# Attention scores for two heads at once: row halves of TensorE, one correction a unit, and the keys' decay moved into the exponential

### What does this kernel compute?

```python
latent_kv = (k + v) @ W_down_kv
k_rec, v_rec = latent_kv @ W_up_k, latent_kv @ W_up_v
scores = einsum('bhqd,bhkd->bhqk', qh, kh) * scale        # also clipped
decay = exp(-0.01 * 0.01 * abs(idx[:, None] - idx[None, :]))
attn = softmax(scores * decay, axis=-1)
out = einsum('bhqk,bhkd->bhqd', attn, vh)                 # then @ Wo
```

### Which lines change?

Unit n is now two heads with one tile of keys (`unit`): per group of four heads the tiles 0 to 3 in turn, and in each the two couples of heads. ROW_STEP 8 puts a head's products on 64 rows (six of eight used, times 8 numbers), an even head on rows 0 to 63 and an odd one on rows 64 to 127; the columns of Wq and Wk are ordered for it. The two score matmuls of a unit contract 64 rows each, in the two halves of the array, into two banks; one signal follows the second. Only queries are folded, by exp(-r q). The keys' factor exp(r k) is one number for each row of scores, and becomes the scale column of the exponential (key_fold). The correction of a unit is one instruction over both banks, 2 x (tile + 1) x 128 elements. The copy of the heads goes from ScalarE to VectorE. Outputs of two units (a duo) are four instructions of 512 queries, two units behind; `shared` comes free by duos. GpSimd's division has nine steps for a batch, the additions of ln_b move into the gathers of the expert stage (AGAIN_AT), the divisions of batches 2 and 3 among the first 16 gathers. `parts` is doubled, `stacked` halved. Statistics and projections stand at other units. In the branch that doesn't run here the reads of queries and keys follow the new order.

```diff
 UNITS = 2 * PAIRS
-QUADS = UNITS // GROUP
+DUOS = UNITS // 2
+DUO_SLOTS = 4
...
-TURN_AFTER = 4 * GROUP + 1
-HALVES = ((0, 3), (1, 2))
+OUTPUTS_AFTER, HEADS_AFTER, TURN_AFTER, NORMAL_AFTER = 4, 11, 13, 15
...
 PRODUCTS = [(0, 0), (0, 1), (1, 0), (0, 2), (2, 0), (1, 1)]
-ROW_STEP = 12
+ROW_STEP = 8
+HEAD_ROWS = HD * ROW_STEP
+COUPLES = HEADS // 2
...
+STACKED = len(PRODUCTS) * 16
...
         shared = sb("shared", [P, 8192])
-        probs_fast = shared[:].rearrange("p (q g n) -> p q g n", q=2, g=GROUP)
+        probs_fast = shared[:].rearrange("p (q c h n) -> p q c h n", q=DUO_SLOTS, c=2, h=2)
...
-        parts = sb("parts", [P, 2, PARTS, S], bf16)
+        parts = sb("parts", [P, 2, 2, PARTS, S], bf16)
...
-        stacked = sb("stacked", [P, 2, 2, HEADS, S], bf16)
-        q_rows, k_rows = stacked[:, 0], stacked[:, 1]
-        stacked_words = stacked[:].rearrange("p a b h s -> p a b (h s)").bitcast(fp32)
+        stacked = sb("stacked", [P, 2, 2, COUPLES, S], bf16)
+        stacked_words = stacked[:].rearrange("p b a j s -> p b (a j s)").bitcast(fp32)
...
-        STATS_AT = (44, 52, 75, 82)
-        PROJECT_GROUPS = (8, 9, 11)
-        PROJECT_AT = [TURN_AFTER + 2 * GROUP * group + 4 for group in PROJECT_GROUPS] + [UNITS + 3 * GROUP + 1]
+        STATS_AT = (54, 64, 75, 93)
+        PROJECT_GROUPS = (9, 11, 13)
+        PROJECT_AT = [TURN_AFTER + 2 * GROUP * group + 4 for group in PROJECT_GROUPS + (GROUPS - 1,)]
         MULTIPLY_AT = [n + 2 for n in PROJECT_AT]
...
+        def unit(n):
+            duo, couple = divmod(n, 2)
+            return duo // QT, duo % QT, couple
...
+        AGAIN_AT = (14, 18, 22, 26)
...
-            for side in range(2):
-                nc.gpsimd.memset(stacked_words[:, side, 0, :], 0.0).then_inc(rows_clear, 1)
+            nc.gpsimd.memset(stacked_words[:, 0, :], 0.0).then_inc(rows_clear, 1)
...
             def split_step(b, step):
...
+                    nc.gpsimd.tensor_tensor(folded[:], qT_sb[:, wide], fold_sb[:, RIGHT, :], ALU.mult).then_inc(pool_step, 1)
...
+                elif step == 5:
+                    pool.wait_ge(qk_ready, 2 * b + 2)
+                    if b >= 2:
+                        pool.wait_ge(rows_in[KEYS][b % 2], STACKED * (b // 2))
+                    nc.gpsimd.tensor_copy(keys[:, 0, :], kT_sb[:, wide]).then_inc(parts_ready[KEYS], 1)
...
+                if i in AGAIN_AT:
+                    shift_again(AGAIN_AT.index(i))
...
-                pool.wait_ge(x_back, 16)
                 for u in range(2):
                     pool.wait_ge(y_out[u], 16 * (Y_PAIRS // 2))
...
-                for n in range(each):
-                    gather(0, n)
-                    if n % 2:
-                        shift_again(n // 2)
-                for n in range(each):
-                    gather(1, n)
+                for b in range(2):
+                    for n in range(each):
+                        gather(b, n)
+                        if splits:
+                            split_step(2 + b, n)
                     if splits:
-                        split_step(2, n)
-                if splits:
-                    split_step(2, 8)
-                    split_step(2, 9)
+                        split_step(2 + b, each)
                 for n in range(each):
                     gather(2, n)
                     combine_step_of(n // 4, n % 4)
                 pool.wait_ge(xb_step, B + 1)
                 for n in range(each):
                     gather(3, n)
-                    if splits:
-                        split_step(3, n)
-                take_root(0)
-                if splits:
-                    split_step(3, 8)
-                    split_step(3, 9)
-                take_root(1)
-                for at in range(4):
-                    combine_step_of(2, at)
+                    if n < 4:
+                        root_step_of(0, n)
+                    else:
+                        combine_step_of(2, n - 4)
+                root_step_of(0, 4)
                 finish_rest(0)
-                for at in range(4):
-                    combine_step_of(3, at)
-                finish_rest(1)
-                take_root(2)
-                take_root(3)
-                finish_rest(2)
-                finish_rest(3)
+                combine(3)
+                for b in range(1, B):
+                    take_root(b)
+                    finish_rest(b)
...
+            def stack_rows(b, kind):
+                for part in range(PARTS):
+                    sp.wait_ge(parts_ready[kind], b * PARTS + part + 1)
+                    for n, product in enumerate(PRODUCTS):
+                        if product[kind == KEYS] == part:
+                            sp.dma_start(stacked[n::ROW_STEP, b % 2, kind, :, :],
+                                         parts[:, b % 2, kind, part, :]).then_inc(rows_in[kind][b % 2], 16)
...
+            stack_rows(0, RIGHT)
+            stack_rows(0, KEYS)
...
-                        sp.wait_ge(fast_scores, 2 * (b - 1) * UNITS // B)
-                    stack_rows(b)
+                        sp.wait_ge(fast_scores, (b - 1) * UNITS // B)
+                    stack_rows(b, RIGHT)
+                    stack_rows(b, KEYS)
...
                 def scores(n):
-                    group, half, g = n // (2 * GROUP), n // GROUP % 2, n % GROUP
-                    b, h = divmod(group * GROUP + g, HEADS)
+                    group, tile, couple = unit(n)
+                    b, pair = divmod(2 * group + couple, COUPLES)
                     if n % (UNITS // B) == 0:
-                        pe.wait_ge(rows_in[b % 2], (b // 2 + 1) * len(PRODUCTS) * 2 * 16)
+                        for kind in (RIGHT, KEYS):
+                            pe.wait_ge(rows_in[kind][b % 2], (b // 2 + 1) * STACKED)
                     if n >= SCORE_SLOTS:
                         pe.wait_ge(fast_probs, n - SCORE_SLOTS + 1)
                     elif n == 1:
                         pe.wait_ge(xT_read, WORK)
-                    for k in range(2):
-                        keys = HALVES[half][k] * P
-                        nc.tensor.matmul(ps[:, score_bank(n) + k, :], k_rows[:, b % 2, h, keys:keys + P],
-                                         q_rows[:, b % 2, h, :], start=True, stop=True).then_inc(fast_scores, 1)
-
-                def outputs(quad, chunk):
-                    k, side = divmod(chunk, 2)
-                    queries = slice(side * S // 2, (side + 1) * S // 2)
-                    group, half = divmod(quad, 2)
-                    tile = HALVES[half][k]
-                    first_tile, last_tile = (half, k) == (0, 0), (half, k) == (1, 1)
-                    if chunk == 0:
-                        pe.wait_ge(fast_probs, (quad + 1) * GROUP)
-                    if first_tile and side == 0:
+                    for head in range(2):
+                        rows = slice(head * HEAD_ROWS, (head + 1) * HEAD_ROWS)
+                        last = nc.tensor.matmul(ps[:, score_bank(n) + head, :], stacked[rows, b % 2, KEYS, pair, tile * P:(tile + 1) * P],
+                                                stacked[rows, b % 2, RIGHT, pair, :], start=True, stop=True)
+                    last.then_inc(fast_scores, 1)
+                def outputs(duo):
+                    group, tile, _ = unit(2 * duo)
+                    pe.wait_ge(fast_probs, 2 * (duo + 1))
+                    if tile == 0:
                         if group:
                             pe.wait_ge(fast_heads, group)
                         else:
...
                             pe.wait_ge(out_clear, 1)
                     for g in range(GROUP):
                         b, h = divmod(group * GROUP + g, HEADS)
-                        last = nc.tensor.matmul(ps[32 * g:32 * g + VW, OUT_BANK, queries], v_sb[:, b * QT + tile, h, :],
-                                                probs_fast[:, quad % 2, g, k * S + queries.start:k * S + queries.stop],
-                                                start=first_tile and side == 0,
-                                                stop=last_tile and side == 1, skip_group_check=True)
-                    if chunk == 3:
-                        last.then_inc(fast_used, 1)
+                        last = nc.tensor.matmul(ps[32 * g:32 * g + VW, OUT_BANK, :], v_sb[:, b * QT + tile, h, :],
+                                                probs_fast[:, duo % DUO_SLOTS, g // 2, g % 2, :],
+                                                start=tile == 0, stop=tile == QT - 1, skip_group_check=True)
+                    last.then_inc(fast_used, 1)
                 def turn(group):
                     pe.wait_ge(fast_heads, group + 1)
...
                 narrow(WORK - 2)
                 scores(1)
                 narrow(WORK - 1)
-                for n in range(UNITS + 5 * GROUP):
+                for n in range(UNITS + 4 * GROUP):
                     if 2 <= n < UNITS:
                         scores(n)
```

(57 more changed lines are left out.)

140 lines of the change are left out of this document (76 added, 64 removed).

### What did one profiled run look like?

The page is one execution under the profiler, slowest core; times in us unless marked ns, Lnnn a source line. Parts: engine busy times, 40 slices in busy tenths (PEclk is TensorE's granted clock), DMA queues, the critical chain, the costliest instruction groups (busy, mean ns, idle before and its releaser), DMA issues.

```text
span 288.5 us, 6083 instructions
## 1 busy us (share of the span) xinstructions
PE 247.6 (86%) x2161; PEld 140.0 (49%) x2185; DVE 219.6 (76%) x558; ACT 202.6 (70%) x351; POOL 183.3 (64%) x192
## 2 busy tenths in 40 slices
PE   0794567989999999978999998999989889999983
PEld 0572144879999999942323332223323332332332
DVE  2828986877786777777788889898899668868841
ACT  2546527445666555687998997899979787978950
POOL 9397917655445556958999999999999993000000
PEclk9998669999999999999999999999999999999996
DMA  6993411342222223115311441113300101000001
GB/s 214 455 403 118 152 38 45 109 156 61 73 74 65 73 76 71 40 48 172 103 36 30 133 142 31 30 27 117 123 2 0 40 0 40 0 2 36 2 0 43
DMA packets 14067, 24.40 MB, mean 85 GB/s; under 512 B 2241, under 2 KB 11105, under 8 KB 13649
## 3 DMA queue, kind: packets, MB, share of 16 engines
q1 hardware_dynamic: 11424, 19.05, 18.5%
q0 software_dynamic: 2272, 4.66, 6.4%
q10 hardware_dynamic: 336, 0.25, 0.3%
HBM read 13.01 MB, written 4.65 MB: 61 GB/s over the span
## 4 chain that ended last, share of the span: by engine, by line
PE 63%; DVE 16%; ACT 9%; issue 6%; DMA 3%; another core or an unknown queue 1%; POOL 0%; DVEq 0%; ACTq 0%
PE ps L671 16%; PE ps L652 14%; PE ps L596 11%; PE ps L607 11%; ACT shared L865 8%; DVE ps L1090 4%; PE ps L685 3%; PE ps L516 2%; DVE shared L981 2%; DMA wvl<-w_router 2%; PE ps L585 2%; PE ps L634 1%; DMA shared<-xn_scr,source_i 1%; DVE panels L1076 1%
## 5 line engine op out<-in xcount | busy, mean ns | idle before, releaser
L865 ACT ACTIVATE shared<-ps 128x1024 f32<-128x1024 f32 x128 | 123.8, 1033 | 14.2 <-DVE ps L1090 11.1
L1090 DVE TENSOR_TENSOR ps<-ps,mend_sb 128x128 f32<-128x128 f32 (+3 forms) x256 | 112.6, 495 | 23.5 <-PE ps L652 17.5
L652 PE MATMUL ps<-stacked 128*128 128x512 bf16 x232 | 69.6, 382 | 12.5 <-ACT shared L865 8.6
L671 PE MATMUL ps<-shared,v_sb 128*9 128x256 f32 x1024 | 72.7, 381 | 0.1
L826 ACT ACTIVATE shared<-ps,shared 128x128 f32<-128x128 f32 x156 | 44.4, 369 | 31.5 <-PE ps L596 29.6
L318 POOL DMA_INDIRECT shared<-xn_scr,source_i x39 | 40.9, 1049 | 36.9 <-PE ps L585 28.4
L1001 DVE COPY shared<-panels 128x1156 f32 x39 | 36.9, 947 | 14.7 <-issue 14.7
L652 PEld LDWEIGHTS ps<-stacked 128*128 128x128 bf16 x256 | 17.3, 97 | 53.7 <-ACT shared L865 32.5
L596 PE MATMUL ps<-shared 128*128 128x128 f32 x312 | 41.4, 276 | 1.3 <-DVE shared L1045 0.7
L607 PE MATMUL ps<-shared 128*128 128x128 f32 x312 | 41.3, 275 | 0.3 <-issue 0.3
L671 PEld LDWEIGHTS ps<-shared,v_sb 128*9 128x9 f32 x1024 | 18.7, 89 | 46.8 <-issue 36.1
(11 more groups left out here) (148 smaller groups left out, 246.1 us busy)
## 6 DMA issues: line engine op xcount, KB each, us to landing
stacked<-parts SPq DMA_DIRECT2D x48, 128.0 KB
panels<-weights SPq DMA_DIRECT2D x1, 4624.0 KB, 17.9
y_scr<-y_rows SPq DMA_DIRECT2D x19, 128.0 KB
x_sb<-x_tiles SPq DMA_DIRECT2D x4, 256.0 KB, 4.9
xn_scr<-x_sb SPq DMA_DIRECT2D x1, 1024.0 KB, 8.9
xnT<-x_tiles SPq DMA_DIRECT2D x1, 1024.0 KB
out<-panels SPq DMA_DIRECT2D x4, 256.0 KB, 2.1
shared<-xn_scr,source_i POOLq DMA_INDIRECT x39
```

What stands on the lines that cost most here:

```text
L652: nc.tensor.matmul(ps[:, score_bank(n) + k, :], k_rows[:, b % 2, h, keys:keys + P], q_rows[:, b % 2, h, :], start=True, stop=True).then_in ...
L671: last = nc.tensor.matmul(ps[32 * g:32 * g + VW, OUT_BANK, queries], v_sb[:, b * QT + tile, h, :], probs_fast[:, quad % 2, g, k * S + quer ...
L865: nc.scalar.activation(probs_fast[:, quad % 2, g, :].rearrange("p (k q) -> p k q", k=2), ps[:, score_bank(n):score_bank(n) + 2, :], ACT.Ex ...
L1090: last = nc.vector.tensor_tensor(scores, scores, mend_sb[:, S - reach:], ALU.mult)
```

### How fast was the old version?

| | before |
|---|---|
| median of 3 runs | 288.74 us (288.53 to 289.74) |
| the profiled execution | 290.41 us, span of its instructions 288.5 us |
| busy: PE, DVE, ACT, POOL | 247.6, 219.6, 202.6, 183.3 us |
| mean granted clock of TensorE | 0.967 of full speed |
| first, last exponential of attention | start at 125.6, 276.8 us |
| transfers stacked<-parts | 48 of 128 KB; the first 12 sent within 11.2 us |
| 1 MB transfer xn_scr<-x_sb | 8.9 us from issue to landing |
| read of the input once more (L452) | sent at 54.3 us |
| clearing of `stacked` (L265, L277) | 2 x 3.5 and 2 x 3.5 us on GpSimd |

### What was expected?

TensorE's order was taken to bound a quiet group, 8.87 us before, and a loop over score slots after, 8.25. 16 groups gave -9.9 and the tail -0.9, so -10.8 us: median 277.9, range 272 to 284.

### Faster or slower?

Faster: a run takes 3.8% less time than it did.

The changed kernel takes 277.73 us, median of 4 runs (277.27 to 278.62), against 288.63 us for the kernel before on the same chip (4 runs, 288.05 to 289.74): ratio 0.9622, 95% interval 0.9583 to 0.9661. The forecast was 277.9 (272 to 284). The profiled execution took 278.62 us with a span of 276.8, against 290.41 and 288.5: 11.7 us of span less; the medians lie 10.9 us apart. Some executions of any kernel here are slower as a whole; ratios leave them out, and so need not be the ratio of the two medians.

The account below looks back on a forecast made before the run.

Parts of the forecast that it names:

- Score products: TensorE in attention: a unit's two 64-row matmuls run at once, keeping it 0.32 us instead of 0.54, ended after 0.38.
- Corrections and heads' copy: VectorE in attention: one correction a unit takes 0.43, 0.70, 0.96 or 1.23 us by tile; heads' copy 0.68.
- The scale column: ScalarE: the exponential's scale read from SBUF costs 0.10 us, so 1.13 each, 1.02 apart, 8.2 a group.
- a column hidden in the overlap: Rival: neighbouring exponentials hide the scale column's cost; group 8.05 us, 3.2 us less, 274.7; chance 0.20.
- What bounds a group after: Attention: two hops of four units through three score slots, 4.19 + 4.06 = 8.25 us a group, gaining 9.9 us.
- Disturbances "I leave": Attention: the 10.3 us where statistics, projection and fill disturb the rhythm were taken to stay the same.
- Start "costed at nothing": GpSimd: dropping the folding of the keys and half of the clearing gains nothing, as neither stands before anybody.
- Tail: After the last exponential: one lump of outputs, 0.98 us, instead of 4 chunks, 1.92; heads' copy 0.1 more; gain 0.9.
- GpSimd's and SyncE's moved work: Four additions among the expert stage's gathers, each making the next 0.3 us late, and SyncE's 48 transfers: costed at nothing.
- serial halves: Rival: a unit's two score products run one after the other; group 9.13 us, 292.0, slower; chance 0.09.
- grown disturbances: Rival: longer corrections and heads' copy leave VectorE less room for statistics; four batches at 1 us more, 282; chance 0.08.
- the lower clock: Rival: less busy TensorE drops to 1.2 GHz for a quarter of the groups, 19 us, 297; chance 0.03.

Follow-up runs that it names:

- The run with one half: Changed kernel, but both score products of a unit read rows 0 to 63, so they share one half of the array: 290.43 us, one run.
- The later turning: Changed kernel with TensorE's turning of the heads behind the product of unit 8g + 15 instead of 8g + 13: 276.31 us, median of 4.
- all three edits: Changed kernel with statistics at units 56, 64, 80, 96, turning two products later, keys folded on GpSimd without scale column: 275.04 us, then 275.75 in a second measurement.

### Why was the prediction right?

The time was 0.2 us off and the mechanism held, score products in two halves at once and TensorE no longer the full engine; the terms did not all.

- **Score products**: right. 0.32 kept and 0.38 to the end were forecast, 0.31 to 0.32 and 0.39 measured, from the column groups of the kernel before. The run with one half gives the price of being wrong: 0.84 us a group.
- **Corrections and heads' copy**: right in their durations. But the gain of joining corrections is 0.06 us a group, since neighbours overlap; it was not a term of the sum.
- **The scale column**: right. 0.10 forecast, 1.12 against 1.02 us measured on the instruction, 1.00 against 0.90 to 0.92 in the spacing of neighbours where none waits, 0.14 to 0.17 on the group. The forecast's rival, a column hidden in the overlap, fell. The Trainium skill ("ScalarE: Activation LUTs", What ACT_TABLE_LOAD costs) has 93 ns for a pointer operand; the trace agrees, with 0.09 to 0.10.
- **"What bounds a group after"**: mis-sized, and the place was wrong. Two hops of four units, 4.19 + 4.06 = 8.25, were forecast; 8.38 was measured, so 16 x 0.49 = 7.8 us instead of 9.9. The failed step is that I closed a loop over exponential, product, lump, product and correction, and left the turning (0.44 in my list, 0.59 kept as it stands now) outside every hop. It stands between two products whose wait is already the last one. The later turning took 0.20 off a group and shows this.
- **Disturbances "I leave"**: mis-sized by 2.2 us, the other way. They fell from 10.3 to 8.1. That a projection costs less in a rhythm in which TensorE is no longer full is a guess; no run was made for it. Some of it may be luck: in the trace of the kernel before two of the four small additions took 1.27 and 1.13 us, in that of the changed kernel none over 0.41, and several of the edited kernels had them long again.
- **Start "costed at nothing"**: wrong by 1 us, of 1.6 measured. With the folding left out, GpSimd's first division ends before VectorE's last comparisons of the routing begin, and these take 0.95 us less. I had looked for who waits for GpSimd and found nobody; the link is that a GpSimd instruction slows a VectorE instruction beside it (last section). The other 0.6 is what runs differ by.
- **Tail**, 0.9 forecast: 0.1. The lump did shrink, from 1.92 to 1.04 us. But TensorE's clock fell: the granted clock of the tail is 0.62, where it was 0.76 in the kernel before, and the turning took 0.73, the products after it 1.12 and 2.07 us. With the full clock, in the run with the statistics moved, the tail took 9.2 us (265.19 to 274.35), 1.5 less than before: the lump's 0.9, and 0.8 from the last eight products, 1.16 us instead of the 1.99 of the kernel before. Over all traces of changed kernels the tail took 9.1 to 11.3 us.
- **GpSimd's and SyncE's moved work**: right. The gather behind a moved addition took 1.70 us instead of 0.94, and GpSimd had caught up two gathers later; TensorE's waits for gathers are 1.1 us in all.

So -7.8 - 2.2 - 1.6 - 0.1 = -11.7 us of span stands against -10.8 forecast. That the median agrees to 0.2 us is in part errors that cancel: with the forecast's scope, phase and tail alone, it was 10.8 against 10.1. And the medians lie 10.9 us apart where the two profiled executions lie 11.8: the profiled one of the kernel before was slower than the three in its median.

Of the four rivals, serial halves were ruled out by the pairs of 0.39, the hidden column by the exponentials; grown disturbances did not come here, but did in several of the edited kernels; the lower clock came in the tail, and in other traces for some microseconds after a wait of 1.2 to 2.1 us, never for a quarter of the groups.

### What carries over to other kernels?

When no engine's own sum reaches the length of a group, write the ring out with the start times of one group and follow the one small gap back to itself; then move whatever on it is not needed yet. Here one number in a schedule was worth 1.4 us. When a kernel hands a few slots round between three engines, look at the tiny instructions in front of a hand-over: one of 0.17 us that can take 2 us beside another engine undid a gain of 16 groups. And compare kernels by groups, not by totals alone, for the same edit gave nothing in one total and 2.7 us in its quiet groups.

### What did the runs show of the hardware?

- A VectorE tensor_scalar of 128x4 fp32 in SBUF takes 0.17 us alone and up to 1.99 us beside a GpSimd addition of 128x512 in SBUF. In eight cases it began inside such an addition and ended 0.02 to 0.04 us after it, whatever was left of it (0.37 to 1.27 us in all). In ten cases (1.33 to 1.99 us) it began inside a GpSimd gather, 0.32 us or more after the gather's start, and ended 0.04 us after the addition behind that gather. In four it began in the first 0.17 us of a gather and took 0.17. batch_norm statistics (0.27 to 0.31 us each) and aggregation (0.14 to 0.18) were not slowed in any run. The Trainium skill ("SBUF — State Buffer", Who interferes with whom) says that a tensor_scalar can take the port pair that VectorE shares with GpSimd and that the second to come blocks until the first is done; the cases that began inside an addition agree, and those that began inside a gather waited for the addition behind it too.
- A larger case: of four VectorE comparisons (tensor_tensor) of 128x1024 (bf16, two inputs from SBUF), 1.21 us each with GpSimd idle, the first took 2.17 when GpSimd's division was still running.
- After each of the three waits of 2.01 to 2.11 us inside attention, TensorE's instructions took up to nearly twice as long for the next few microseconds: granted clock 0.57 from 186 to 190 us in the first run of all three edits. Shorter waits were followed by it in some traces and not in others: 1.22 us twice in the changed kernel, granted 1.00 from 230.5 to 234 us in the first trace and 0.51 in the second; 1.64 us in the first run of all three edits, without it.
- Two score products in different row halves start 3 to 6 ns apart and end after 0.39 us, in the same half after 0.60; one alone takes 0.38.
- Corrections of 256 elements of PSUM last 0.42 us, but neighbours overlap by some 0.09, so that ten small ones take hardly longer than five of twice the size.
